# q of the first two token blocks from x minus mean, with rstd applied on leaving PSUM, and a new order of the first loads

## The diff under test

q of blocks 0 and 1 is made from `xm` = x - mean (bfloat16); `relu(rstd * y) = max(y, 0) * rstd`, so VectorE applies rstd as it evicts q, and ScalarE evicts no q of these blocks. The normalized x (`lnx`) of both blocks is still made, for k and v, later in VectorE's order. The statistics of block 1 stand behind q of block 0, not within it, and q's outputs use banks 0 to 5 in turn. GpSimd asks for wq once the sixth piece of x0 has landed and for wk and wv behind the sixth piece of x1; SyncE asks for x1 behind the fourth piece of wq. Apart from that, squares of block 7 move between evictions in block 6, GpSimd's wait in block 6 moves one subtile ahead, and in the last layer norm's split one of two copies goes from ScalarE to VectorE.

```diff
 def gbank(g):
-    return g % 8 if g < 16 else g % 4
-def gfree(g):
-    return g - 7 if g < 20 else g - 3
+    return g % 6 if g < 16 else g % 4
+def gprev(g):
+    return g - 6 if g < 16 else g - 4
...
 def q_first(i):
-                    T.wait_ge(s_lnx, 8 * i + c + 1)
+                    T.wait_ge(s_xm, 8 * i + c + 1)
...
                         mm = T.matmul(PB[gbank(g)][:, :], wq_sb[:, c, j * 128:(j + 1) * 128],
-                                      lnx[i][:, c, :], start=(c == 0), stop=(c == CK - 1))
+                                      xm[:, i, c, :], start=(c == 0), stop=(c == CK - 1))
...
-                    if i == 0 and 1 <= c < 5:
-                        stats_tile(1, 2 * c - 2)
-                        stats_tile(1, 2 * c - 1)
...
             q_first(0)
             qproj(0, 6)
             qproj(0, 7)
+            for c in range(CK):
+                stats_tile(1, c)
             q_first(1)
...
 # ScalarE
             def rows(i):
+                if i < NPRE:
+                    A.wait_ge(s_nmean, i + 1)
+                    A.activation(var[:, :], nmean[:, :], AF.Square).then_inc(s_msq, 1)
...
-            for j in range(6):
-                evict_q(0, j)
-            evict_q(0, 6)
-            evict_q(0, 7)
-            for j in range(CK):
-                evict_q(1, j)
...
             def split_hi(b):
-                A.activation(hl2[:, 0, :], sumx2[:, :], AF.Copy)
-                A.wait_ge(s_sadd2, 8 * b + 8)
-                A.activation(hl2[:, 2, :], sums2[:, :], AF.Copy).then_inc(s_hi2, 1)
+                A.activation(hl2[:, 0, :], sumx2[:, :], AF.Copy).then_inc(s_hi2, 1)
...
-                        if i == 6 and s == 0 and jt == 0:
-                            square(7, 7)
+                        if i == 6 and s == 0 and jt >= 1:
+                            square(7, 4 + jt)
...
 # VectorE
+            def center(i, c):
+                V.wait_ge((s_x0 if i == 0 else s_x1f)[c], 16)
+                V.wait_ge(s_nmean, i + 1)
+                V.tensor_tensor(xm[:, i, c, :], x0f[:, c, :] if i == 0 else x1f[:, c, :],
+                                nmean[:, :], ALU.add).then_inc(s_xm, 1)
+            def evict_q(i, j):
+                g = gq(i, j)
+                V.wait_ge(s_mmg, g + 1)
+                if j == 0:
+                    V.wait_ge(s_rstd, i + 1)
+                    if i == 1:
+                        V.wait_ge(s_lnx, CK)
+                        V.wait_ge(s_xm, CK)
+                V.scalar_tensor_tensor((qout if i == 0 else qpre)[:, j // 4, j % 4, :],
+                                       PB[gbank(g)][:, :], 0.0, rstd[:, :] if i == 0 else rstd1[:, :],
+                                       ALU.max, ALU.mult).then_inc(s_qev, 1)
...
+            def mean(i):
+                V.wait_ge(s_mmst, i + 1)
+                if i == 1:
+                    V.wait_ge(s_xm, CK)
+                    V.wait_ge(s_rown, 1)
+                V.tensor_scalar(nmean[:, :], PSX[:, :], -1.0 / C, None,
+                                ALU.mult).then_inc(s_nmean, 1)
...
+            def center_and_rows(i):
+                mean(i)
+                for c in range(CK):
+                    center(i, c)
+                    if c == 1:
+                        row_var(i)
+                    if c == 5:
+                        row_shift(i)
...
             for c in range(CK):
                 cast(0, c)
-            rows(0)
-            apply_direct(0)
-            rows(1)
-            apply_direct(1)
+            center_and_rows(0)
+            apply_direct(0, 0, 4)
+            for c in range(4):
+                cast(1, c)
+            for j in range(6):
+                evict_q(0, j)
+            cast(1, 4)
+            cast(1, 5)
+            apply_direct(0, 4, 5)
+            evict_q(0, 6)
+            cast(1, 6)
+            evict_q(0, 7)
+            cast(1, 7)
+            center_and_rows(1)
+            apply_direct(0, 5, CK)
+            for j in range(CK):
+                evict_q(1, j)
+            apply_direct(1, 0, CK)
...
             def split_lo(b):
                 V.wait_ge(s_sadd2, 8 * b + 8)
+                dve_then(V.tensor_copy(hl2[:, 2, :], sums2[:, :]))
...
 # GpSimd
-            G.wait_ge(s_x1f[0], 16)
+            G.wait_ge(s_x0[5], 16)
             for c in range(CK):
                 G.dma_start(wq_sb[:, c, :], wq_d[:, c, :]).then_inc(s_wq[c], 16)
+            G.wait_ge(s_x1f[5], 16)
             for jt in range(4):
...
-                    if i == 6 and s == 1:
+                    if i == 6 and s == 0:
                         G.wait_ge(s_shl, 8 - NPRE)
...
 # SyncE
             for c in range(CK):
                 Y.dma_start(x0f[:, c, :], xb_d[0, :, c, :]).then_inc(s_x0[c], 16)
+            Y.wait_ge(s_wq[3], 16)
             for c in range(CK):
                 Y.dma_start(x1f[:, c, :], xb_d[1, :, c, :]).then_inc(s_x1f[c], 16)
```

More of the change, by code:

```diff
@@ L176, in build_nc @@
         x1f = AT("x1f", [128, CK, NB], F32, O_W1 + 48 * KB)
+        xm = AT("xm", [128, 2, CK, NB], BF16, O_WP)
+        rstd1 = AT("rstd1", [128, NB], F32, O_W1 + 16 * KB)
+        nmean = AT("nmean", [128, NB], F32, O_W1 + 20 * KB)
+        nm1 = AT("nm1", [128, NB], F32, O_W1 + 18 * KB)
         kacc = AT("kacc", [128, C], F32, O_KA)
@@ L227, in build_nc @@
         s_cast = S("s_cast")
+        s_cast1 = S("s_cast1")
+        s_xm = S("s_xm")
+        s_nmean = S("s_nmean")
+        s_qev = S("s_qev")
         s_xa = [S("s_xa0"), S("s_xa1")]
@@ L304, in act_then, with wait_evicted @@
             nc.scalar.wait_ge(s_act, n_act[0])
+        def wait_evicted(engine, g):
+            if g < 16:
+                engine.wait_ge(s_qev, g + 1)
+            else:
+                engine.wait_ge(s_gev, g - 15)
         def scaled(b, c):
@@ L317, in stats_tile @@
             def stats_tile(i, c):
-                if i >= 1:
-                    T.wait_ge(s_rown, i)
-                T.wait_ge(s_cast, 8 * i + c + 1)
+                if i == 0:
+                    T.wait_ge(s_cast, c + 1)
+                else:
+                    T.wait_ge(s_rown, 1)
+                    T.wait_ge(s_cast1, c + 1)
                 T.matmul(PSX[:, :], onesA[:, :], xc0[:, c, :] if i == 0 else xa[:, 1, c, :],
@@ L330, in stats @@
                 T.wait_ge(s_shl, i - NPRE + 1)
-                if i == NPRE:
-                    T.wait_ge(s_gev, 16)
                 T.wait_ge(s_lnx, 8 * i)
@@ L352, in q_first @@
                         if c == 0 and i == 1:
-                            T.wait_ge(s_gev, gfree(g))
+                            wait_evicted(T, gprev(g))
                         mm = T.matmul(PB[gbank(g)][:, :], wq_sb[:, c, j * 128:(j + 1) * 128],
-                                      lnx[i][:, c, :], start=(c == 0), stop=(c == CK - 1))
+                                      xm[:, i, c, :], start=(c == 0), stop=(c == CK - 1))
                         if c == CK - 1:
                             mm.then_inc(s_mmg, 1)
-                    if i == 0 and 1 <= c < 5:
-                        stats_tile(1, 2 * c - 2)
-                        stats_tile(1, 2 * c - 1)
             def qproj(i, j):
                 g = gq(i, j)
[L364 to L368, removed]
+                T.wait_ge(s_xm if i < NPRE else s_lnx, 8 * i + 8)
+                wait_evicted(T, gprev(g))
                 for c in range(CK):
                     mm = T.matmul(PB[gbank(g)][:, :], wq_sb[:, c, j * 128:(j + 1) * 128],
-                                  lnx[i][:, c, :], start=(c == 0), stop=(c == CK - 1))
+                                  xm[:, i, c, :] if i < NPRE else lnx[i][:, c, :],
+                                  start=(c == 0), stop=(c == CK - 1))
                 mm.then_inc(s_mmg, 1)
@@ L390, in context @@
                 i, s = n // NSUB, n % NSUB
-                T.wait_ge(s_gev, gkv(i, s, 3) + 1)
+                if n == 0:
+                    wait_evicted(T, 15)
+                wait_evicted(T, gkv(i, s, 3))
                 for p in range(CK):
@@ L474, in ffn1_first @@
                         if c == 0:
-                            T.wait_ge(s_gev, NG - 3 + w)
+                            T.wait_ge(s_gev, NG - 19 + w)
                         mm = T.matmul(PB[w][:, :], w1_sb[:, w // 4, c, (w % 4) * 128:(w % 4 + 1) * 128],
@@ L632, in rows @@
                 A.wait_ge(s_mmst, i + 1)
-                if i >= 1:
+                if i == 1:
+                    A.wait_ge(s_rstd, 1)
+                if i < NPRE:
+                    A.wait_ge(s_nmean, i + 1)
+                    A.activation(var[:, :], nmean[:, :], AF.Square).then_inc(s_msq, 1)
+                else:
                     A.wait_ge(s_lnx, 8 * i)
-                A.activation(var[:, :], PSX[:, :], AF.Square, scale=1.0 / C).then_inc(s_msq, 1)
+                    A.activation(var[:, :], PSX[:, :], AF.Square,
+                                 scale=1.0 / C).then_inc(s_msq, 1)
                 A.wait_ge(s_rowv, i + 1)
```

(62 more changed lines are left out.)

## The computation

```python
x = x + attn(layernorm(x))        # x: (8, 4096, 1024) float32
x = x + ffn(layernorm(x))

def layernorm(x):                 # eps = 1e-5
    return (x - mean(x)) / sqrt(var(x) + eps)

def attn(x):                      # 16 heads of 64
    q, k, v = split(x @ w_qkv.T)
    q, k = relu(q), relu(k)
    z = 1 / (sum_n(k) . q + eps)
    context = v k^T               # per head, summed over the 4096 tokens
    return ((context q) * z) @ w_proj.T + b_proj

def ffn(x):                       # width 4096
    return relu(x @ w1 + b1) @ w2 + b2
```

## Baseline

| what | value |
|---|---|
| time, median of 3 runs | 1395.01 us (1394.05 to 1395.87) |
| time of the profiled execution | 1394.39 us |
| its span (slowest of 8 cores, core 6) | 1393.3 us |
| spans of the 8 cores | 1388.4 to 1393.3 us |
| TensorE busy | 1369.9 us (98%) |
| VectorE busy | 639.8 us (46%) |
| ScalarE busy | 427.9 us (31%) |
| GpSimd busy | 251.3 us (18%) |
| TensorE's waits over 0.4 us, by line and releaser | L354 for wq 10.4 us; L321 for the cast of x0 8.1; L339 for hl 1.2; L463 for hl 0.5 |

### Profiler output for the unedited kernel

One profiled execution on the slowest core, in us unless ns is written; L12 is line 12 of the kernel. 1 busy time (PEld: TensorE's weight loads), 2 busy tenths in 40 slices (PEclk: granted clock), 3 DMA queues, 4 the chain that ended last, 5 costly groups with the idle time before them and its releaser, 6 DMA issues.

```text
span 1393.3 us, 18865 instructions; the slowest of 8 cores (1388.4 to 1393.3 us)
## 1 busy us (share of the span) xinstructions
PE 1369.9 (98%) x6522; PEld 626.6 (45%) x6522; DVE 639.8 (46%) x944; ACT 427.9 (31%) x682; POOL 251.3 (18%) x188
## 2 busy tenths in 40 slices
PE   4999999999999999999999999999999999999999
PEld 1444444444444444444444444444444444444444
DVE  5347666682554443553344345433524443462122
ACT  3354445443541321232223113222321321232211
POOL 2032231223140220032002203200320220032000
PEclk8999999999999999999999999999999999999999
DMA  9955335501898003001200300120030003001001
GB/s 196 193 95 102 68 82 114 107 1 61 140 190 169 1 16 136 1 1 68 84 1 1 151 1 1 46 106 1 1 148 4 1 16 136 0 2 61 0 1 61
DMA packets 18299, 89.32 MB, mean 64 GB/s; under 512 B 2320, under 2 KB 2592, under 8 KB 13088
## 3 DMA queue, kind: packets, MB, share of 16 engines
q0 software_dynamic: 4704, 31.48, 13.7%
q1 hardware_dynamic: 13504, 56.63, 12.2%
HBM read 92.30 MB, written 25.17 MB: 84 GB/s over the span
## 4 chain that ended last, share of the span: by engine, by line
PE 95%; DMA 2%; DVE 1%; issue 1%; ACT 1%; SPq 0%; DVEq 0%; POOL 0%; ACTq 0%; POOLq 0%
PE PB L513 32%; PE PB L491 31%; PE PB L384 14%; PE PB L451 8%; PE PB L370 6%; PE PB L354 1%; PE PB L393 1%; DMA wq_sb<-wq 1%; DMA x1f<-xb 1%; PE PB L476 0%; DVE lnx L916 0%; SPq L1260 0%; PE PB L424 0%; DVE sums L852 0%; DVE hl L868 0%
## 5 line engine op out<-in xcount | busy, mean ns | idle before, releaser
L513 PE MATMUL PB<-h,w 128*128 128x512 bf16 x2040 | 447.8, 379 | 0.0
L491 PE MATMUL PB<-ln,w_sb 128*128 128x512 bf16 x2016 | 440.3, 379 | 0.3 <-ACT h L723 0.3
L723 ACT ACTIVATE h<-PB,b1c_sb 128x512 bf16<-128x512 f32 x256 | 175.6, 687 | 541.8 <-PE PB L491 535.4
L513 PEld LDWEIGHTS PB<-h,w 128*128 128x128 bf16 x2040 | 199.6, 98 | 240.7
L491 PEld LDWEIGHTS PB<-ln,w_sb 128*128 128x128 bf16 x2016 | 197.2, 98 | 238.4 <-issue 0.7
L1061 DVE TENSOR_TENSOR x1b<-x1b,PB 128x512 f32<-128x512 f32 x95 | 65.3, 687 | 128.4 <-PE PB L513 128.0
L384 PE MATMUL PB<-wv_sb,lnx 128*128 128x512 bf16 x512 | 115.9, 379 | 0.0
L384 PE MATMUL PB<-wk_sb,lnx 128*128 128x512 bf16 x512 | 115.2, 379 | 0.1
L451 PE MATMUL PB<-qz,m_sb 128*128 128x512 bf16 x512 | 111.8, 379 | 0.0
L1149 POOL TENSOR_TENSOR kacc<-kacc,kt 128x1024 f32<-128x1024 f32 x31 | 69.1, 2229 | 199.8 <-ACT kt L666 197.3
L1061 DVE TENSOR_TENSOR x1a<-x1a,PB 128x512 f32<-128x512 f32 x96 | 66.0, 687 | 83.6 <-PE PB L513 83.3
(11 more groups left out here) (153 smaller groups left out, 937.1 us busy)
## 6 DMA issues: line engine op xcount, KB each, us to landing
w_sb<-w POOLq DMA_DIRECT2D x8, 1024.0 KB, 20.1
qz<-qsc SPq DMA_DIRECT2D x8, 1024.0 KB, 10.5
w<-w POOLq DMA_DIRECT2D x4, 2048.0 KB, 26.0
x1b<-xb SPq DMA_DIRECT2D x4, 2048.0 KB, 9.1
outb<-x1a SPq DMA_DIRECT2D x16, 512.0 KB, 2.9
outb<-x1b SPq DMA_DIRECT2D x15, 512.0 KB, 2.7
xa<-xb POOLq DMA_DIRECT2D x6, 1024.0 KB, 10.0
x1a<-xb SPq DMA_DIRECT2D x3, 2048.0 KB, 8.6
```

Source lines behind the costliest of these rows:

```text
L491: mm = T.matmul(PB[n % 2][:, :], w1_sb[:, w // 4, c, (w % 4) * 128:(w % 4 + 1) * 128], ln2[:, c, :], start=(c == 0), stop=(c == CK - 1))
L513: mm = T.matmul(PB[2 + m % 2][:, :], w2_sb[k][:, wl, d * 128:(d + 1) * 128], h[:, wl, :], start=(wl == 0), stop=(wl == QW - 1))
L723: A.activation(h[:, wl, :], PB[bank][:, :], AF.Relu, bias=b1c[:, QW * k + wl:QW * k + wl + 1]).then_inc(s_hev, 1)
```

## Measured

New time over old: 1.0016, so close to no change.

| | median us | ratio to before, 95% interval |
|---|---|---|
| before | 1394.87 (20 runs) | |
| after | 1396.99 (20 runs) | 1.0016 (1.0009 to 1.0023) |

The change costs 0.16%. The profiled execution after has a span of 1396.8 us on its slowest core (core 6; the others 1388.7 to 1396.7). A few disturbed runs, far above the rest, are in the lists of times and not in the ratios.

The account below looks back on a forecast made before the run. TensorE, busy 98% of the span, bounds the kernel; k of block 0 was to start at 53.6 us, 6.4 before 60.02, with at most half a microsecond from the last splits. Likeliest 1388.5 us, range 1383.5 to 1393.5.

Parts of the forecast that it names:

- The loads: Front of the kernel: x0 in by 12 us, wq and x1 both by about 33, the eighth wq piece near 31.
- The last two take 3.45, to 36: End of q(0): six first outputs end near 32.5 us, the last two take 3.45 us more, to 36.
- The statistics of block 1: Between q(0) and q(1): x1's statistics end at 38.2 us, the mean at 39, the first centred tile at 39.8.
- q(1) at full rate: Block 1's q on TensorE: eight outputs take 10.36 + 3.45, 13.8 us, to end at 53.6.
- my 53.6: Start of k of block 0: forecast at 53.6 us, 6.4 us before the 60.02 of the kernel before.
- The clock: Strongest adverse case: x1 lands at 43 us, idle TensorE restarts at half clock, third block's x holds ScalarE: 1398 us.
- Later stages: Moves of the last splits: worth half a microsecond at most.
- The rival that x1 is asked for too late: Theory B of the experiments: block 1's statistics cannot be had before, whatever VectorE does first; no chance given.

## Review

### Why the prediction was wrong

The forecast was 1388.5 us, 0.47% faster; measured is 0.16% slower. The main cause is VectorE's program order. The change makes VectorE evict q of block 0, behind four casts of x1, and x1, asked for at 24.2 us where it had been at 5.4, has its fourth piece there only at 35.8. TensorE of the slowest core, with six outputs done at 32.76, waits 4.26 us for a free bank. With the evictions alone moved ahead of the casts the kernel took 1393.9 us in place of 1397.0, with casts and evictions laid in the order in which TensorE needs them 1391.0, 0.19% below the kernel before.

- **The loads: right at the one end, off at the other.** The first tile for q came at 16.1 us for 20.0, the eighth piece of wq was used at 31.3 where I had said 31, and the six first outputs of q(0) were done at 32.76 (forecast 32.5). But x1 was to be in by 33, from 171 and 243 GB/s; while wq alone was loaded only 105 GB/s were written, its fourth piece came at 24.1, x1 was asked for only then, and its last piece landed at 38.3. The 171 came from the same load at another moment: pieces of wq landed in its stretch too, at 29.3 and 31.0 us. Why the rate was lower at the load's beginning, no run shows.
- **"The last two take 3.45, to 36": the step that failed.** They ended at 43.49, 7.5 us late: 4.26 of wait for VectorE and 3.02 of half clock (6.47 - 3.45) behind it. I had written "VectorE evicts, casts x1's last piece" and so read its program as if the evictions came first; the diff has four casts ahead of them, each with a wait for x1. Nor does the prediction name the bank: before, the last two outputs used banks 6 and 7 and waited for block 1's row statistics (the chain of waits there runs through ScalarE and VectorE from 38.6 to 42.6 us, which is no small gap, though TensorE had work meanwhile); now they take banks 0 and 1 and wait for the first two evictions. Leaving them banks 6 and 7 was not tried. That VectorE takes its work strictly in order is what the trace shows: the eviction begins at 36.19, straight behind the fourth cast, though its input was done at 32.76. The Trainium skill, "TensorE: Matmul & The Clock Gate", section "Architectural detail: the array is 16× 32×32, not 1× 128×128", says the same: VectorE's queue is a strict first-in-first-out; the trace agrees with its 3.4 us between the two.
- **The statistics of block 1: mis-sized by 1.6 us.** I had given 3.8 us from the end of q(0) to the start of q(1), counting one pair of matmuls. All 16 stand behind q(0) in TensorE's program: 3.45, and then 1.97 for mean and first centred tile with TensorE idle, 5.4 in all. Before, this chain lay under q of block 0.
- **q(1) at full rate: mis-sized by 2.1 us.** It took 12.27 + 3.62 in place of 13.8, at a mean granted clock of 0.86 in its first part. The three terms, 7.5 + 1.6 + 2.1, are the 11.2 us between my 53.6 and the 64.82 at which k of block 0 began.
- **The clock was named as a danger, and put in the wrong place.** I had given the half clock to the case that x1 lands at 43 us. It came with x1's fourth piece at 35.8. When TensorE was given 20 needless matmuls during the 4.3 us wait, the last two outputs took 3.4 to 3.6 us again and the kernel 1395.1: 1.9 us of the loss, 1.5 by the ratios to before, is clock at the least.
- **Later stages: small, and they gave back.** From the start of k the kernel took 1332.0 us, 1.3 less than before; the 1.2 us wait for the sums of block 2 and the 0.5 us wait in the second layer norm were gone. I had allowed half a microsecond.
- **The rival that x1 is asked for too late does not hold.** With x1 asked for right behind x0 the eviction no longer waits, but wq's pieces take 17.5 us in place of 10.7 to land, q(0) ends near 42.8, and the kernel took 1397.7 us; a request between the two was not tried. The Trainium skill, "DMA: Bandwidth & Descriptors", section "🔬 SWDGE vs HWDGE vs iDMA", says that software and hardware queues feed different internal queues of an engine, which takes them in turn; the trace agrees in that wq's pieces, asked for behind x1 and on the other queue, landed among x1's (the first at 21.9 us, x1's last at 29.8), but it does not show the turns.
- **How much of the forecast was there.** With VectorE's order laid anew and the 2 us gap before q(1) filled, k began at 56.7 us and the kernel took 1389.9, 0.23% less than before. The last 3.1 us to 53.6 are the gap between q(0) and q(1), 6.9 us there in place of 3.8: 5.4 for the matmuls with ones, mean and centring, and 1.5 by which casts of x1 hold these matmuls up. The last piece of x1 had landed by 37.3 us and was cast at 39.3, with VectorE busy without a break from 35.1, so the 1.5 us come through VectorE's queue of casts and five evictions; x1's landing had held that queue up by 1.0 us earlier. That 1389.9 lies so near the forecast is in part chance: k began 3.1 us late, but the stages behind it took 2.0 us less than before and the kernel before itself 1.0 us less on that chip.

### What to carry to other kernels

When work moves to another engine, read that engine's whole program around the new place: whatever stands ahead of it, with all its waits, is now ahead of its consumer too. Lay each engine's order by when the data arrive and who waits for the result, and lay it anew when the loads are reordered: the same order gained 3 us with late x1 and lost 2 us with early x1. And count idle time of TensorE at more than its length, since the matmuls behind it can run at half clock.

### What the runs showed of the hardware

- A wait of 4.26 us was followed by 16 matmuls in 6.47 us in place of 3.45; with the wait filled they took 3.4 to 3.62 on all eight cores. In the same execution of the changed kernel they took 4.93 to 5.30 us behind waits of 3.37 to 3.58, 5.06 behind 4.43, and 3.61 behind waits of 1.64 and 1.80.
- Much shorter idle time was followed by it as well, but not everywhere: in the changed kernel all cores wait 1.99 us before q(1), and its first 48 matmuls took 12.21 us on four cores and 10.52 on the other four. With VectorE's order laid anew two of the eight cores were slow behind the same 1.99 us, and with 8 matmuls put into it, 0.26 us of it left, none.
- While wq was the only large load, in pieces of 256 KB cast on the way, 83 GB/s were written from 16 to 20 us and 147 from 20 to 24, with the queue engines at 1.00 and 1.02 busy. In the kernel before, with loads of wk and wv asked for behind it, 171 were written in a stretch of 3.15 us in which two pieces of wq landed. A rate read from one stretch of a load did not hold for another; why, no run here shows.
